# A macaron block with sine attention: sigmoid scales in registers, other transfers in row 0, the last row projected on the chip

**Profile.** One profiled execution on the slowest core, in us unless ns is written; L12 is line 12 of the kernel. 1 busy time (PEld: TensorE's weight loads), 2 busy tenths in 40 slices (PEclk: granted clock), 3 DMA queues, 4 the chain that ended last, 5 costly groups with the idle time before them and its releaser, 6 DMA issues.

```text
span 2991.1 us, 31091 instructions
## 1 busy us (share of the span) xinstructions
PE 2142.3 (72%) x8457; PEld 1092.1 (37%) x8457; DVE 2736.1 (91%) x2393; ACT 2901.9 (97%) x2101; POOL 257.3 (9%) x371
## 2 busy tenths in 40 slices
PE   6677777777777777777777777777777777776763
PEld 4333333343333343333343333433333433333331
DVE  8799999999999999999999999999999999889884
ACT  6899999999999999999999999999999999999994
POOL 3010001001010010001001010010101000010000
PEclk7899999999999999999999999999999999999996
DMA  4474455654455654455644555544456544556320
GB/s 112 126 151 92 112 114 112 128 117 91 109 121 105 137 106 93 107 117 122 126 101 97 111 112 125 132 89 109 109 105 139 111 98 106 116 109 125 77 65 21
DMA packets 101119, 325.97 MB, mean 109 GB/s; under 512 B 38219, under 2 KB 39378, under 8 KB 78546
## 3 DMA queue, kind: packets, MB, share of 16 engines
q1 hardware_dynamic: 71938, 240.80, 33.3%
q0 software_dynamic: 28704, 84.44, 16.4%
q10 hardware_dynamic: 432, 0.20, 0.0%
HBM read 216.22 MB, written 103.55 MB: 107 GB/s over the span
## 4 chain that ended last, share of the span: by engine, by line
ACT 59%; issue 22%; DVE 10%; PE 5%; DMA 2%; SPq 2%; ACTq 1%; POOL 0%; DVEq 0%; POOLq 0%
ACT sins L1116 44%; ACT acc L1125 12%; DVE acc L1490 9%; PE ps L745 4%; ACT L1125 1%; ACT L1116 1%; DMA kt<-k_image 1%; SPq L508 1%; ACTq L1114 1%; DMA k_image<-k_sp 1%; SPq L470 0%; PE ps L667 0%; PE ps L662 0%; ACT hc L1131 0%; ACT wa L1138 0%
## 5 line engine op out<-in xcount | busy, mean ns | idle before, releaser
L1116 ACT ACTIVATE sins<-ps 128x1536 f32<-128x1536 f32 (+1 forms) x1728 | 2305.5, 1521 | 32.6 <-PE ps L745 26.6
L745 PE MATMUL ps<-qt,kt 128*128 128x512 f32 x5120 | 1683.4, 439 | 551.5 <-ACT sins L1116 507.6
L1490 DVE SCALAR_TENSOR_TENSOR acc<-acc,ratio,sins 128x2048 f32<-128x2048 f32 x768 | 1749.7, 2344 | 3.7 <-ACT sins L1116 3.7
L745 PEld LDWEIGHTS ps<-qt,kt 128*128 128x128 f32 x5120 | 852.3, 193 | 1289.0 <-ACT sins L1116 1157.2
L1490 DVE SCALAR_TENSOR_TENSOR acc<-sins,ratio 128x2048 f32<-128x2048 f32 x256 | 593.9, 2340 | 143.6 <-ACT sins L1116 143.3
L1125 ACT ACTIVATE acc<-acc,alpha_s 128x2048 f32<-128x2048 f32 x256 | 490.9, 1991 | 0.4
L753 PE MATMUL ps<-acc,v_s 128*32 128x512 f32 x2296 | 306.4, 639 | 163.5 <-ACT acc L1125 163.2
L753 PEld LDWEIGHTS ps<-acc,v_s 128*32 128x32 f32 x2296 | 56.3, 116 | 380.6 <-ACT acc L1125 262.2
L1003 POOL DMA_DIRECT2D q_image<-q_hi x60 | 34.8, 580 | 1464.1 <-DMA kt<-k_image 1407.2
L673 PE MATMUL ps<-hTa,wqk 128*128 128x256 f32 x120 | 48.6, 521 | 95.6 <-DVE xk L1289 95.6
L1006 POOL DMA_DIRECT2D k_image<-k_sp x180 | 100.7, 567 | 3.8 <-issue 3.8
(11 more groups left out here) (147 smaller groups left out, 705.3 us busy)
## 6 DMA issues: line engine op xcount, KB each, us to landing
qt<-q_image SPq DMA_DIRECT2D x504, 320.0 KB, 5.9
q_image<-q_hi POOLq DMA_DIRECT2D x60, 640.0 KB, 12.2
kt<-k_image SPq DMA_DIRECT2D x252, 128.0 KB, 6.7
k_image<-k_sp POOLq DMA_DIRECT2D x192, 128.0 KB, 15.6
q_image<-q_lo POOLq DMA_DIRECT2D x30, 640.0 KB, 13.0
oT_scratch<-o_sb SPq DMA_DIRECT2D x256, 16.0 KB
hc<-oT_scratch SPq DMA_DIRECT2D x16, 256.0 KB, 2.7
xc<-x_scratch SPq DMA_DIRECT2D x16, 256.0 KB, 2.7
```

The lines of the kernel that those rows point to most:

```text
L745: mm = nc.tensor.matmul(ps[:, (s % SETS) * BANKS_SET + i, :], kt[:, slot, a, P * kb:P * (kb + 1)], qt[:, slot, f, :], start=True, stop=True)
L1116: act.activation(ring[:, at:at + hi - lo, :], ps[:, bank:bank + hi - lo, :], ACT.Sin, scale=-TWO_PI_DOWN).then_inc(b_sin, 1)
L1490: ins = nc.vector.scalar_tensor_tensor(out=acc[:, unit, :], in0=before, scalar=ratio[:, h, f - 1:f], in1=sins[:, m % SINS, :], op0=ALU.mul ...
```

**Starting point.**

| what | value |
|---|---|
| time, median of three | 2993.26 us |
| the profiled execution | 2992.89 us, span 2991.1 us |
| mean granted TensorE clock | 0.93 |
| busy: PE, DVE, ACT, POOL | 2142.3, 2736.1, 2901.9, 257.3 us |
| chain that ended last | ACT 59%, issue 22%, DVE 10%, PE 5%, DMA 2% |
| sigmoids (L1125) | 256 of 128x2048, mean 1991 ns |
| sines (L1116) of 128x1536 | 1664, mean 1538 ns |
| ACT's idle time before sines | 26.6 us on PE, 4.9 us on DVE |
| of this between 240 and 2850 us | 2.5 us, all on PE |
| DVE's idle time before the first additions of a unit | 143.6 us on ACT |
| ACT idle before the last tanh | 36.1 us |
| first sine, first sigmoid | at 28.4 us, at 128.3 us |

**Task.**

```python
x = x + 0.5 * ffn(layernorm(x))
x = x + attn(layernorm(x))
x = x + 0.5 * ffn(layernorm(x))

def ffn(x):      # three products with 128 x 128 weights
    return tanh(x @ weight @ aux_weight1 @ aux_weight2 + bias)

def attn(x):
    q, k, v = heads(x @ Wq.T + bq), heads(x @ Wk.T + bk), heads(x @ Wv.T + bv)
    sim = q @ k.T / sqrt(8) / (abs(temperature) + 0.1)
    scores = sum(alpha[h, f] * sin(2 * pi * sim / FREQS[f] + phi[h, f]) for f in range(5))
    w = sigmoid(scores)
    w = w / (sum(w, -1) + 1e-10)
    out = merge_heads(w @ v) @ Wo.T + bo
    return layernorm(out) * gamma + beta
```

**Change tried.**

1. Setup copies the last alphas of the 16 heads to one partition (`scale_row`); ACT loads them into 16 registers once, in row 0, and each sigmoid takes its scale from a register.
2. Row 0: the image leaves out the heads of the pairs that are copied directly; pair 1's transfers are issued in another order; the image of row 1 is written later; five evictions of the start (two of pair 0, then keys, queries and a transposed x) go from DVE to ACT.
3. The last row is not sent through DRAM. PE spreads the denominators of PV's rows with a selector matrix, DVE inverts and multiplies, and PE multiplies with rows of Wo laid out as PV's rows are (`wo_rows`, loaded into the free query tile). The last unit's sigmoid and all that follows are split in two parts of 256 queries.

```diff
+            def load_scales():
+                act.wait_ge(s_scale, 1)
+                act.reg_load(scales, scale_row[0:1, :].bitcast(mybir.dt.int32))
...
-                    act.activation(acc[:, u, :], acc[:, u, :], ACT.Sigmoid,
-                                   scale=alpha_s[:, h, NF - 1:NF]).then_inc(b_sig, 1)
+                    act.activation(acc[:, u, :], acc[:, u, :], ACT.Sigmoid, scale=scales[h]).then_inc(b_sig, 1)
+            def last_sigmoids(b, half):
+                sigmoids(b, half, range(1, UNITS - 1))
+                u = UNITS - 1
...
+                for part in range(PARTS):
+                    cols = slice(TC * L // PARTS * part, TC * L // PARTS * (part + 1))
+                    act.activation(acc[:, u, cols], acc[:, u, cols], ACT.Sigmoid,
+                                   scale=scales[half * UNITS + u]).then_inc(b_sig, 1)
...
+        def first_image_heads(part):
+            return slice(part * H // 2 + (2 * FIRST_PAIRS if part == 0 else 0), (part + 1) * H // 2)
...
             def write_queries(n, part):
-                heads = slice(part * H // 2, (part + 1) * H // 2)
-                rows_p = slice(part * P // 2, (part + 1) * P // 2)
+                heads = first_image_heads(part)
+                rows_p = slice(HD * heads.start, HD * heads.stop)
...
                 if first:
+                    pool.wait_ge(b_ld[0], PAIRS_HALF * PAIR_DMAS * 16)
                     write_image(1, 0)
...
+                    if isinstance(b, int) and b == 0 and half == 0 and s == KEYS_TAKE:
...
+                        act.activation(xk[:, :], ps[:, BK_A, :], ACT.Identity, bias=bqk[:, 1:2]).then_inc(b_xk, 1)
+                    if isinstance(b, int) and b == 0 and half == 0 and s == QUERIES_TAKE:
...
+                        act.activation(xq[:, :], ps[:, BK_A, :], ACT.Identity, bias=bqk[:, 0:1]).then_inc(b_xq, 1)
+                    if isinstance(b, int) and b == 0 and half == 0 and s == X_T_TAKE:
...
+                        act.activation(wa[:, :, :], by_token(BK_B), ACT.Copy).then_inc(a_c1, 1)
...
+            def spread_denominators(half, part, bank):
+                cols = columns(part) if half == 1 else slice(0, L)
+                nc.tensor.matmul(ps[:, bank, cols], den_of, o_sb[:, half, cols], start=True, stop=True).then_inc(t_den, 1)
+
+            def project_rows(half, part):
+                for t in range(TC)[tokens(part)]:
+                    mm = nc.tensor.matmul(ps[:, BK_Y + part, P * t:P * (t + 1)], o_sb[:, half, P * t:P * (t + 1)],
+                                          wo_rows[:, half, :], start=False, stop=(half == 1 and t + 1 == TP * (part + 1)))
+                return mm
...
+            def invert_spread(n, bank, cols):
+                dve.wait_ge(t_den, n)
+                nc.vector.tensor_scalar(rc[:, cols], ps[:, bank, cols], 1e-10, None, ALU.add).then_inc(t_eps, 1)
+                dve.wait_ge(t_eps, n)
+                nc.vector.reciprocal(rc[:, cols], rc[:, cols]).then_inc(t_inv, 1)
...
+            invert_spread(1, BK_A, slice(0, L))
+            normalise_rows(1, 0, slice(0, L))
             copy_pv(LAST, 1)
-            invert_denominators(LAST)
-            normalise_heads(B)
-            layer_norms(B, B, False, True)
-            normalise_x2(B)
-            copy_x2_transposed(B)
-            make_out(B)
+            invert_spread(2, BK_DEN, columns(0))
+            normalise_rows(2, 1, columns(0))
+            invert_spread(3, BK_DEN + 1, columns(1))
+            projection_stats(0)
+            normalise_rows(3, 1, columns(1))
+            projection_stats(1)
+            for part in range(PARTS):
+                add_projection(part)
+            for part in range(PARTS):
+                normalise_last(part)
+            for part in range(PARTS):
+                make_last(part)
```

More of the change, by code:

```diff
@@ L32 @@
 NCONST = 527
+C_DEN = NCONST
+NCONST_ALL = NCONST + P
 def constants():
-    c = np.zeros((P, NCONST), np.float32)
+    c = np.zeros((P, NCONST_ALL), np.float32)
     c[:, C_IDENT:C_IDENT + P] = np.eye(P)
@@ L63, in constants @@
     c[:, C_ONE] = const
+    row = np.arange(P)
+    of_head = row[row % RQ < HD]
+    c[of_head // RQ * RQ + HD, C_DEN + of_head] = 1.0
     return c
@@ L303, in build @@
         c_st = sem("c_out_stored")
+        t_zero = sem("last_row_projection_rows_zeroed")
+        t_sel = sem("last_row_denominator_selector_loaded")
+        t_wo = sem("last_row_projection_rows_loaded")
+        t_den = sem("last_row_denominators_spread")
+        t_eps = sem("last_row_denominators_guarded")
+        t_inv = sem("last_row_denominators_inverted")
+        t_on = sem("last_row_heads_normalised")
+        t_y = sem("last_row_projection_in_psum")
+        t_yst = sem("last_row_projection_stats")
+        t_ymv = sem("last_row_projection_moments")
+        t_yvar = sem("last_row_guarded_variance")
+        t_yrs = sem("last_row_rstd")
+        t_z = sem("last_row_projection_centred_times_gamma")
+        t_x2 = sem("last_row_x2_ready")
+        t_xst = sem("last_row_x2_stats")
+        t_xmv = sem("last_row_x2_moments")
+        t_xvar = sem("last_row_x2_guarded_variance")
+        t_xrs = sem("last_row_x2_rstd")
+        t_n = sem("last_row_x2_normalised")
+        t_t = sem("last_row_x2_transposed_in_psum")
+        t_c = sem("last_row_x2_transposed_in_sbuf")
+        t_ff = sem("last_row_ffn_in_psum")
+        t_th = sem("last_row_tanh_ready")
+        t_out = sem("last_row_out_ready")
         N_CONST = 8
@@ L317, in by_token, with tokens, columns @@
             return ps[:, bank, :].rearrange("p (t d) -> p t d", t=TC)
+        PARTS = 2
+        TP = TC // PARTS
+        BK_Y, BK_DEN, BK_T = 0, 2, 4
+        def tokens(part):
+            return slice(TP * part, TP * (part + 1))
+        def columns(part):
+            return slice(L // PARTS * part, L // PARTS * (part + 1))
         def by_head(src, half):
@@ L349, in build @@
         FIRST_DMAS, FIRST_KEY_DMAS = 20, 12
+        FIRST_PAIRS = 2
         KEY_STEPS = 4
@@ L462, in first_pair_queries @@
             def first_pair_queries(pair):
[L464 to L468, removed]
+                for c in range(2):
+                    for at, t in ((0, q_hi), (1, q_lo), (2, q_hi)):
+                        for a in range(2):
+                            h = 2 * pair + a
                             to = P // 2 * a + R * c + HD * at
-                            sp.dma_start(qt[to:to + HD, pair, :, :].bitcast(F32).rearrange("r f l -> r (f l)"), src).then_inc(b_first, 16)
+                            sp.dma_start(qt[to:to + HD, pair, :, :].bitcast(F32).rearrange("r f l -> r (f l)"),
+                                         t[HD * h:HD * (h + 1), :, :].bitcast(F32).rearrange("r f l -> r (f l)")).then_inc(b_first, 16)
             sp.wait_ge(s_ones, 5)
@@ L569, in store_out, with load_projection_rows @@
                 sp.dma_start(out[bass.ds(i, 1)].rearrange("o (p t) d -> p (o t) d", t=TC), xc[:, :, :]).then_inc(c_st, 16)
+            def load_projection_rows():
+                sp.wait_ge(t_zero, 1)
+                sp.dma_start(den_of, consts[:, C_DEN:C_DEN + P]).then_inc(t_sel, 16)
+                for half in range(HALVES):
+                    for q in range(QPH):
+                        for g in range(G):
+                            to, of = R * g + RQ * q, HD * (half * UNITS + q * G + g)
+                            sp.dma_start(wo_rows[to:to + HD, half, :], woT[of:of + HD, :]).then_inc(t_wo, 16)
             def row(i, first, further, more, last):
@@ L584, in row @@
                     load_reciprocals(i - 1)
-                if not last:
+                if not last and not first:
                     move_hT(i)
@@ L593, in row @@
                     store_x1(i + FIRST)
-                store_heads(i, 0)
+                if not last:
+                    store_heads(i, 0)
                 if more:
@@ L598, in row @@
                 next_pair(i, 5)
+                if last:
+                    load_projection_rows()
                 if not last:
@@ L894, in row @@
                             beside_second_half(b, s, first, further, last)
+                        if end and s == LAST_DEN:
+                            pe.wait_ge(b_o, b * HALVES + 1 + COPY_CREDIT)
+                            pe.wait_ge(c_z, b)
+                            pe.wait_ge(t_sel, 16)
+                            spread_denominators(0, 0, BK_A)
                     if not end:
@@ L918, in row @@
                             x_transposed(BK_A, t)
-                    pe.wait_ge(b_sig, b * UNITS_ROW + (half + 1) * UNITS)
+                    if end:
+                        pe.wait_ge(b_sin, B * SETS_ROW + SET_CREDIT)
+                        pe.wait_ge(t_wo, H * 16)
+                        pe.wait_ge(t_on, 1)
+                        for part in range(PARTS):
+                            fill_bias(BK_Y + part, 0)
+                            project_rows(0, part)
```

(133 more changed lines are left out.)

46 lines of the change are left out of this document (24 added, 22 removed).

**Forecast.** ACT was taken to set the pace away from both ends; 2993 us less 24 (sigmoids), 16 (end) and 6 (row 0) gave 2947 us, range 2933 to 2964, faster 0.95.

**After the run.** The edit saved 1.8% of the run time.

The changed kernel takes 2939.86 us, median of four runs (2936.61 to 2941.41), beside 2993.91 us for the kernel before in the same comparison: ratio 0.9818, 95% interval 0.9801 to 0.9835. It is 54 us faster, against a forecast of 46 (2947, range 2933 to 2964).

What follows compares the result with a forecast made beforehand.

Steps and rivals of the forecast that it cites:

- The sigmoids: 256 sigmoids on ACT, 1.89 us apart: the scale read from SBUF costs 0.09 us each; a register saves 24 us.
- DVE's slack: Each half: DVE's idle time is larger than the 0.75 us saved there, so nearly all 24 us are on the path.
- The way to the slower side: Sigmoids: register scale makes ACT's issue wait over 0.18 us each, giving back all 46 us, 2996 us; slower 0.03.
- The end: Last sigmoid's end to the output's completion: 37.4 us fall to 21 on the new path without DRAM, 16 saved.
- Row 0: ACT's waits, 5.6 us for pair 2's angles and some 11 nearby, lie behind image writes now smaller and later; net 6 saved.
- The load of the registers: Row 0: loading 16 values into registers costs 1 to 2 us, set against the savings there.

**Why the prediction was right, and where its terms were off.**

The prediction was 2947 us, 46 less than before: 24 from the sigmoids, 16 from the end, 6 from row 0. Measured were 2939.9 us, 54 less. That the sum came within 7 us is in part luck: row 0 gave over twice its term, and the end 3 us less than its own. The main cause of the outcome is the sigmoids' scale in a register: with the scales read from the tile in SBUF again and nothing else put back the kernel took 2966.2 us, 26.3 more; with the registers alone added to the kernel before it took 2968.6, 26.2 less. That is half of the gain. The rest lies in the last row, which no longer goes through DRAM (12.9 us from the last sigmoid to the output, by the profiles), and in row 0 with the setup (13.8 us without its share of the sigmoids).

**The sigmoids: right, 24 forecast, 26 measured.** The step was that ACT sets the pace from end to end of the middle, and that a sigmoid is 0.09 us slower than two copies from SBUF and a rate of 0.83 ns a column let expect, because of the scale it reads. The prediction calls this the sines' rate, which its rows don't give: 1.34 us for 1536 columns are 0.87 ns a column, and the slope from the copies (0.52 us for 512) to the sines is 0.80. The sigmoids with registers bear 0.83 out: from 0.52 us at 512 columns to 1.80 at 2048. The spacing fell from 1.89 to 1.80 us, the busy time from 1991 to 1899 ns. The Trainium skill (ScalarE: Activation LUTs, What ACT_TABLE_LOAD costs) says that each pointer operand of an ACTIVATE adds about 93 ns; the traces agree, with 92. Over the 240 sigmoids of the middle 0.093 us make 22.3 of the 25.3 us found there. A further 2.2 us are small waits for PE at the end of a half: eight in the kernel before, 2.5 us in all between 235 and 2835 us, seven and 2.0 us with the scales read from the tile again, one or two and 0.2 to 0.6 us in the six kernels with the registers in use. Why they go with the scale's read was not tested.

**DVE's slack: right.** The step was that DVE has idle time enough to follow. Its idle time before the first additions fell from 143.6 to 110.7 us and ACT never waited for it in the middle.

**The way to the slower side did not occur, and its price was wrongly summed.** It was that a register operand makes ACT's issue wait before every sigmoid, by more than 0.18 us over the 1.89 us of the kernel before, for 2996 us. But 0.18 us over 1.89 on 256 sigmoids add 46 us, and with the 22 saved at the end and in row 0 that would be 3017 us; 0.09 over 1.89, which is 0.18 over the expected 1.80, would already have given back the gain. Seven sigmoids take 12.70 us in one piece, 1.80 us each, with no gap.

**The end: right in kind, 16 forecast, 12.9 measured.** From the last sigmoid's end to the output were 37.4 us before, 21 forecast and 24.5 measured. The mis-sized term is PV, 3.0 of the 3.5 us missed: 1.9 us from the last sigmoid to its end were forecast, 4.9 measured. Half of the last 16 products of PV were meant to run under the second part of the split sigmoid, but PE had the bias fills and the projection of the first half's rows in its order before them (2909.88 to 2912.08), and all 16 came after the sigmoid had ended (2910.72). With this block put behind them PV ended 2.75 us after the sigmoid, and the way to the output was 22.1 us instead of 24.5, in the one execution that was profiled. The split of the last sigmoid thus bought nothing for PV in the change as made. The reciprocals were sized well (1.8 us forecast for 256 columns, 1.75 measured).

**Row 0: right in direction, 6 forecast, 13.8 measured, the largest miss.** By the profiles half 1 of row 0 (from its first sine to its first sigmoid) gave 13.0 us, half 2 (from there to its own first sigmoid) gave 4.3, of which 0.7 are its sigmoids and the rest is not clear of what this half varies by (95.2 us again with only the sigmoids' scales put back), and the setup took 2.7 longer in that execution; others of the same setup had their first sine at 28.4 to 29.1 us, beside 28.4 before. The prediction put ACT's 5.6 us before pair 2's angles and some 11 us nearby down to image writes. That was a misreading for the largest of the latter: 5.68 us before pair 1's sines stand behind pair 1's own transfers, which do not go over the image. Two single steps, each undone alone, were measured in half 1: the image without the heads that are copied directly, 5.3 us in that half (2.8 in the whole time), and the order of pair 1's twelve transfers, 3.8 us (3.2 in the whole time). The order shortens their issue from 15.9 to 9.8 us and takes away most of that stall for pair 1 (5.68 us before, 0.62 after). The 2.8 and 3.2 us in the whole time are at the edge of what the runs can tell; the shares of the half, counted from the first sine, are clear. Some 4 of the 13 us of half 1 stay with what was not tried alone, or with an interplay: the evictions that went from DVE to ACT, the earlier reciprocal root on POOL, and a change of SP's order. In the kernel before, pair 3's load is issued behind the move of the transposed x, at 97.90 us, 20.8 us after pair 2's, and ACT stands 2.16 us for it at 108.95; the changed kernel issues it ahead of that move, at 78.72 us, 14.7 after pair 2's, and ACT does not stand for it. The wait before row 1's image is worth nothing that can be shown: without it the kernel took 2939.4 us. The jam on SP's queue moved from the stores of the heads (four in 11.59 us) to a pair's loads (four in 10.42 us).

**The load of the registers: sized well for the time, though the load itself can be far longer.** 1 to 2 us were forecast as its cost. Where the registers were added alone the load of 16 values took 5.30 us and left ACT idle for 3.18, but the half in which it stands grew by only 1.4 us. In the changed kernel it took 1.54 us beside other work of ACT and left no gap. With row 0's first image holding all its heads again it took 5.47 us and left a gap of 3.90, but the fifth sine behind it came 38.9 us after the first of all, as it did in the changed kernel (38.8), where ACT waits for DVE at that place.

**What to carry to other kernels.**

On an engine that sets the pace, look for the fixed part of its instructions: a scale read from SBUF, the same for the whole instruction, cost 0.09 us here, 24 us over 256 sigmoids, and a register did away with it. Where a long instruction is split so that another engine can start early, check that engine's own order: what stands in front of the early work there cancels the split. When transfers of one kind are issued in a row, try another order of them, and read the issue times on the queue, not only the landing.

**What the runs showed of the hardware that was not expected.**

The same products of the setup, by the timeline, in the kernel before:

```profile
11.10 1.16 PE L667 MATMUL ps<-wf,acc 128*128 128x128 f32 x8
```

and after:

```profile
11.47 2.08 PE L737 MATMUL ps<-wf,acc 128*128 128x128 f32 x8
```

The granted clock of 11 to 14 us is given as 1.00 in both, the upper of the two levels (2.4 GHz). A later group of the setup, before:

```profile
19.43 3.78 PE L673 MATMUL ps<-hT,acc 128*128 128x256 f32 x8 [0.69 <-ACT hT L1066]
```

and after:

```profile
22.18 3.78 PE L743 MATMUL ps<-hT,acc 128*128 128x256 f32 x8 [0.83 <-ACT hT L1181]
```

These take the same time, at a granted clock of 0.50 (1.2 GHz) before, 18 to 22 us, and of 1.00 after, 22 to 26 us. And eight products of 128x128 take 2.08 us at the end of the kernel before, at 2970.70 us, where the clock is given as 0.50. So in the setup of this execution the products ran at the pace that goes with 1.2 GHz elsewhere, while the profile gives 1.00. Of the eight executions profiled here five had their first sine at 28.3 to 29.1 us, and three, with products of this kind at 2.08 us, at 29.9 to 32.1. This moves the total by up to 4 us with no change in the setup's code; what brings it about stays open.

While POOL's writes of an image are under way, four DMA issues on SP's queue can take over 10 us, against mostly 1.3 to 3 us otherwise, whichever transfers they are: 11.54 us (stores of heads, before), 10.42 us (loads of a pair, after). That the writes are the cause is read from the two falling together; moving the write moved the slow issues with it. And twelve transfers of the same shape took 9.8 us to issue with alternating heads, 15.8 us head by head; why was not tested.
